# Four graph layers on one core: edge indices loaded by SyncE's DMA instead of copied by GpSimd, and inner loops aligned with hinted backward branches

### What is the reference?

```python
h = jnp.maximum(_layernorm(x), 0.0)
# layer 0, attention: 4 heads of 32
attn = leaky_relu((concat[Wh[src], Wh[dst]] * a).sum(-1), 0.2) + edge_feat @ W_e.T
ex   = exp(attn - segment_max(attn, dst)[dst])
agg  = segment_sum(ex / (segment_sum(ex, dst)[dst] + 1e-9) * Wh[src], dst)
x = x + _layer_norm(gelu(agg))
# layer 1, weighted sum
x = x + gelu(gelu(segment_sum(h[src] * edge_weight, dst)) @ W.T + b)
# layer 2, tensor product of h[src] with 9 edge harmonics over 5 paths, 32x32 weights
x = x + segment_sum(tensor_product(h[src], edge_attr_9), dst)
# layer 3, mean of the neighbours, two matmuls, then batch norm over the nodes
out = segment_sum(h[src], dst) / max(count, 1) @ W_l.T + b_l + h @ W_r.T
x = x + batch_norm(out)
```

### Which lines change?

`srci` is gone, and so is its load. `slots` is now filled by a DMA that SyncE issues for each visit straight from the `src` array in HBM (`load_slots`), with one semaphore for each of the 4 buffers; the load of visit v waits for an event of visit v - 4. GpSimd no longer reads the visit's pair into registers, copies or waits for its copy; it waits for the semaphore. SyncE therefore runs the visit loop in all four layers (before: only in the tensor product).

```diff
@@ build
-        srci = psb("srci", [P, T], I32)
@@ phase_visits
-                sp.dma_start(srci[:], src).then_inc(loaded, 16)
...
-                pe.wait_ge(loaded, 80)
+                pe.wait_ge(loaded, 64)
@@ class Visits
-    def serve(self, sp, users, turn=None):
+    def serve(self, sp, users, turn):
...
-            if turn:
-                self.page(sp, pg, turn, 0)
-
-    def page(self, eng, pg, turn, depth):
+            self.page(sp, pg, turn, 0)
+
+    def page(self, eng, pg, turn, depth, hinted=True):
...
-        with eng.Fori(0, groups - 1) as g:
+        with in_one_block(self.nc, eng, groups - 1, hinted) as g:
             for u in range(R):
                 turn(*(visit(g * R, R + u - lag) for lag in range(depth + 1)))
@@
+def load_slots(vis, sp, slots, slotted, seen, visit):
+    i, r, v = visit
+    tile, _ = vis.pair(sp, i)
+    seen.wait(sp, v - R)
+    sp.nop(nofuse=True)
+    sp.dma_start(slots[:, r * G:(r + 1) * G], vis.srcs[:, ds(tile, G)]).then_inc(slotted[r], 16)
+    return tile
@@
-def gather_rows(vis, pool, table, width, slots, rows, copied, landed, free):
+def gather_rows(vis, pool, table, width, slots, rows, slotted, landed, free):
     g = vis.nc.gpsimd
-    copied.start(pool)
     def turn(visit):
         i, r, v = visit
-        tile, _ = vis.pair(pool, i)
         for used in free:
             used.wait(pool, v - R)
-        g.tensor_copy(slots[:, r * G:(r + 1) * G], vis.srci[:, ds(tile, G)]).then_inc(copied.sem, 1)
-        copied.wait(pool, v)
+        pool.wait_ge(slotted[r], (v - r) * (16 // R) + 16)
         g.nop(nofuse=True)
         for t in range(G):
             g.indirect_dma_start(...)
@@
+def in_one_block(nc, eng, count, hinted=True):
+    return nc.Fori(0, count, engines=(eng.engine,), hint_back_edge=hinted, head_slot={eng.engine: 0})
@@ in_pairs, and every call of it in the node phases
-    with eng.Fori(0, STEPS // 2 - 1) as half:
+    with in_one_block(nc, eng, STEPS // 2 - 1) as half:
@@ phase_attention; phase_sum with ev["agg"], phase_tensor_product with ev["scaled"] in place of ev["z_"]
-                vis.serve(sp, 4)
+                vis.serve(sp, 4, lambda visit: load_slots(vis, sp, slots, slotted, ev["z_"], visit))
@@ phase_first_table, phase_last: plain loops over the steps (one shown of four)
-                with act.Fori(0, STEPS) as it:
+                with in_one_block(nc, act, STEPS) as it:
```

More of the change, by code:

```diff
@@ L177, in build @@
         baseB = psb("baseB", [P, PG])
-        phase_visits(nc, dst, src, ident, iota, dstf, srci, identf, iotaf, epsc, meta, sums, aux,
+        phase_visits(nc, dst, ident, iota, dstf, identf, iotaf, epsc, meta, sums, aux,
                      visit_base, visit_pair)
-        env = (nc, dstf, srci, identf, iotaf, epsc, meta, pairs, baseB, sums, aux, visit_base, visit_pair)
+        env = (nc, dstf, src, identf, iotaf, epsc, meta, pairs, baseB, sums, aux, visit_base, visit_pair)
         with nc.sbuf_tensor("efw", [P, STEPS * EC * G * H], F32) as efw:
@@ L191, in build, with phase_visits @@
         phase_last(env, x3, table3, WlT, WrT, bl, gamma, beta, out)
-def phase_visits(nc, dst, src, ident, iota, dstf, srci, identf, iotaf, epsc, meta, sums, aux,
+def phase_visits(nc, dst, ident, iota, dstf, identf, iotaf, epsc, meta, sums, aux,
                  visit_base, visit_pair):
@@ L293, in _ @@
                 c(v.memset(aux[0:H, :], -1e9))
-                dve.wait_ge(loaded, 80)
+                dve.wait_ge(loaded, 64)
                 c(v.tensor_copy(dstf[:], dsti[:]))
@@ L385, in __init__ @@
     def __init__(self, env, sem):
-        (self.nc, self.dstf, self.srci, self.identf, self.iotaf, self.epsc, self.meta, self.pairs, self.baseB,
+        (self.nc, self.dstf, self.srcs, self.identf, self.iotaf, self.epsc, self.meta, self.pairs, self.baseB,
          self.sums, self.aux, self.visit_base, self.visit_pair) = env
@@ L420, in page, with loop @@
             turn(*(visit(groups * R - R, R + u - lag) if lag > u else None for lag in range(depth + 1)))
-    def loop(self, eng, turn, depth=0):
+    def loop(self, eng, turn, depth=0, hinted=True):
         npages = eng.value_load(self.meta[0:1, 0:1], min_val=1, max_val=PAGES)
         with eng.Fori(0, npages) as pg:
-            self.page(eng, pg, turn, depth)
+            self.page(eng, pg, turn, depth, hinted)
             eng.drain().then_inc(self.page_done, 1)
@@ L467, in wait_landed, with in_pairs @@
     eng.wait_ge(landed[r], (v - r) * (16 * G // R) + 16 * G)
-def in_pairs(eng, turn):
+def in_one_block(nc, eng, count, hinted=True):
+    return nc.Fori(0, count, engines=(eng.engine,), hint_back_edge=hinted, head_slot={eng.engine: 0})
+def in_pairs(nc, eng, turn):
     turn((0, 0), None)
     turn((1, 1), (0, 0))
-    with eng.Fori(0, STEPS // 2 - 1) as half:
+    with in_one_block(nc, eng, STEPS // 2 - 1) as half:
         i = half * 2 + 2
@@ L545, in phase_first_table @@
 def phase_first_table(env, x, W0, W0T, aT, WeT, ef, efw, table0, sh, shx, CG):
-    nc, dstf, srci, identf, iotaf, epsc, meta, pairs, baseB, sums, aux, visit_base, visit_pair = env
+    nc, dstf, srcs, identf, iotaf, epsc, meta, pairs, baseB, sums, aux, visit_base, visit_pair = env
     with ExitStack() as ctx:
@@ L673, in turn @@
                         ins.then_inc(ev["projected"].sem, 1)
-                in_pairs(pe, turn)
+                in_pairs(nc, pe, turn)
             @block.scalar
@@ L764, in turn @@
                         assert c.n == 8, c.n
-                in_pairs(dve, turn)
+                in_pairs(nc, dve, turn)
 def phase_attention(env, efw, table0):
-    nc, dstf, srci, identf, iotaf, epsc, meta, pairs, baseB, sums, aux, visit_base, visit_pair = env
+    nc, dstf, srcs, identf, iotaf, epsc, meta, pairs, baseB, sums, aux, visit_base, visit_pair = env
     with ExitStack() as ctx:
@@ L834, in phase_attention @@
         landed = [sem(f"landed{r}") for r in range(R)]
+        slotted = [sem(f"slotted{r}") for r in range(R)]
         setup, setup_chain = sem("setup"), sem("setup_chain")
-        names = ("copied rel_ far_ wsd_ sdn_ hot_ phT_ hotT_ sd sg zs_ z_ z2_ attn_ hi_ r1_ mid_ lo_ ppT_ partsT_ "
+        names = ("rel_ far_ wsd_ sdn_ hot_ phT_ hotT_ sd sg zs_ z_ z2_ attn_ hi_ r1_ mid_ lo_ ppT_ partsT_ "
                  "cmax_ wm_ nm mnew dm_ mhi_ mr1_ mmid_ mlo_ sc mg ms_ e1_ e2_ ex msg_ weighed pagg_ aggden topT_ ptr_ num1 num2 "
@@ L848, in _ @@
             def _(sp):
-                vis.serve(sp, 4)
+                vis.serve(sp, 4, lambda visit: load_slots(vis, sp, slots, slotted, ev["z_"], visit))
             @block.gpsimd
             def _(pool):
-                gather_rows(vis, pool, table0, DW, slots, rows, ev["copied"], landed, [ev["msg_"], ev["weighed"]])
+                gather_rows(vis, pool, table0, DW, slots, rows, slotted, landed, [ev["msg_"], ev["weighed"]])
             @block.tensor
@@ L1188, in turn @@
                     weigh(2, GV)
-                vis.loop(dve, turn, 4)
+                vis.loop(dve, turn, 4, hinted=True)
 def phase_sum(env, layer, table, weights):
-    nc, dstf, srci, identf, iotaf, epsc, meta, pairs, baseB, sums, aux, visit_base, visit_pair = env
+    nc, dstf, srcs, identf, iotaf, epsc, meta, pairs, baseB, sums, aux, visit_base, visit_pair = env
     counts = weights is None
@@ L1213, in phase_sum @@
         landed = [sem(f"landed{r}") for r in range(R)]
+        slotted = [sem(f"slotted{r}") for r in range(R)]
         loaded, cleared = sem("loaded"), sem("cleared")
-        ev = {n: Event(sem(n)) for n in ("copied", "rel_", "hot_", "agg", "added", "counted")}
+        ev = {n: Event(sem(n)) for n in ("rel_", "hot_", "agg", "added", "counted")}
         with nc.Block() as block:
@@ L1221, in _ @@
                     sp.dma_start(wts[:], weights).then_inc(loaded, 16)
-                vis.serve(sp, 3)
+                vis.serve(sp, 3, lambda visit: load_slots(vis, sp, slots, slotted, ev["agg"], visit))
             @block.gpsimd
             def _(pool):
-                gather_rows(vis, pool, table, D, slots, rows, ev["copied"], landed, [ev["agg"]])
+                gather_rows(vis, pool, table, D, slots, rows, slotted, landed, [ev["agg"]])
             @block.vector
@@ L1324, in phase_tensor_product @@
         ev = {n: Event(sem(n)) for n in
-              ("copied", "rel_", "hot_", "even_", "odd_", "both_", "x1_", "made", "pfac_", "scaled", "agg", "win_", "msg_", "added")}
+              ("rel_", "hot_", "even_", "odd_", "both_", "x1_", "made", "pfac_", "scaled", "agg", "win_", "msg_", "added")}
         BLK = ((0, 128), (128, 96), (224, 128))
@@ L1334, in turn @@
                     i, r, v = visit
-                    tile, node = vis.pair(sp, i)
+                    tile = load_slots(vis, sp, slots, slotted, ev["scaled"], visit)
                     ev["scaled"].wait(sp, v - R)
@@ L1343, in _ @@
             def _(pool):
-                gather_rows(vis, pool, table, D, slots, rows, ev["copied"], landed, [ev["scaled"], ev["x1_"]])
```

(9 more changed lines are left out.)

### Where does the old version spend its time?

The page is one execution under the profiler, slowest core; times in us unless marked ns, Lnnn a source line. Parts: engine busy times, 40 slices in busy tenths (PEclk is TensorE's granted clock), DMA queues, the critical chain, the costliest instruction groups (busy, mean ns, idle before and its releaser), DMA issues. The chain is left out here.

```text
span 10650.6 us, 153766 instructions
## 1 busy us (share of the span) xinstructions
PE 5904.6 (55%) x41435; PEld 5330.5 (50%) x41747; DVE 5872.3 (55%) x17648; ACT 2457.0 (23%) x7923; POOL 6627.9 (62%) x7605
## 2 busy tenths in 40 slices
PE   5677777777613333333335777777753555555554
PEld 4555555555413333333325767777753555555553
DVE  7788888888872222222247777777763222222225
ACT  2455555555530000000032322223220000000000
POOL 1566666666417777777736777777755777777750
PEclk7788988898855555555557888888876777777775
DMA  5221212122121111111132222222222111111112
GB/s 177 55 45 44 46 44 46 45 45 46 44 69 48 48 48 48 48 48 48 48 82 59 54 54 54 54 54 54 54 71 72 48 48 48 48 48 48 49 49 62
DMA packets 366149, 586.62 MB, mean 55 GB/s; under 512 B 114774, under 2 KB 243542, under 8 KB 365852
## 3 DMA queue, kind: packets, MB, share of 16 engines
q0 software_dynamic: 227776, 500.09, 18.5%
q1 hardware_dynamic: 138076, 83.95, 2.7%
HBM read 518.23 MB, written 65.35 MB: 55 GB/s over the span
## 5 line engine op out<-in xcount | busy, mean ns | idle before, releaser
L459 POOL DMA_INDIRECT s_rows<-table,s_slots x3328 | 3173.4, 954 | 1261.7 <-issue 929.9
L1287 PE MATMUL s_pagg<-s_hot,s_rows 128*128 128x128 f32 x6656 | 1289.0, 374 | 1542.7 <-DMA s_rows<-table,s_slots 1472.2
L1287 PEld LDWEIGHTS s_pagg<-s_hot,s_rows 128*128 128x128 f32 x6656 | 1235.9, 286 | 1595.6 <-issue 1595.6
L459 POOL DMA_INDIRECT p_rows<-table,p_slots x1664 | 1594.3, 958 | 630.7 <-issue 470.0
L459 POOL DMA_INDIRECT a_rows<-table,a_slots x1664 | 1590.6, 956 | 631.2 <-issue 428.2
L1455 PE MATMUL p_pagg<-p_hot,p_prod 128*128 128x128 f32 (+1 forms) x9984 | 1506.6, 325 | 677.2 <-issue 610.2
L1455 PEld LDWEIGHTS p_pagg<-p_hot,p_prod 128*128 128x128 f32 (+1 forms) x9984 | 1471.8, 228 | 712.1 <-issue 712.1
L1263 DVE TENSOR_TENSOR sums<-sums,s_pagg 128x128 f32 x416 | 120.1, 289 | 3083.0 <-PE s_pagg L1287 3083.0
L1285 PE MATMUL s_pagg<-s_hot,s_ones 128*128 128x128 f32 x3328 | 759.6, 421 | 1058.1 <-DMA s_rows<-table,s_slots 995.6
L1285 PEld LDWEIGHTS s_pagg<-s_hot,s_ones 128*128 128x128 f32 x3328 | 708.5, 324 | 1091.5 <-issue 928.4
L1062 DVE TENSOR_REDUCE a_tmax<-a_pz 128x4 f32<-128x512 f32 x1664 | 1133.5, 685 | 31.5 <-PE a_pz L874 14.4
(11 more groups left out here) (289 smaller groups left out, 8861.1 us busy)
## 6 DMA issues: line engine op xcount, KB each, us to landing
s_rows<-table,s_slots POOLq DMA_INDIRECT x3328
a_rows<-table,a_slots POOLq DMA_INDIRECT x1664
p_rows<-table,p_slots POOLq DMA_INDIRECT x1664
x<-n_xout SPq DMA_DIRECT2D x42, 448.0 KB
table<-n_hout SPq DMA_DIRECT2D x42, 448.0 KB
t_eft<-in_ef POOLq DMA_DIRECT2D x14, 960.0 KB, 8.3
shx<-t_fac SPq DMA_DIRECT2D x14, 960.0 KB, 3.9
p_fac<-shx SPq DMA_DIRECT2D x208, 64.0 KB
```

The source lines that it names most:

```text
L459: g.indirect_dma_start(rows[:, r, t, 0:width], None, table, bass.IndirectOffsetOnAxis(slots[:, r * G + t:r * G + t + 1], 0)).then_inc(land ...
L1287: ins = pe.matmul(pagg[:, q, 0, 0:P], rows[:, r, t, :], hot[:, q, t, :], start=(t == 0), stop=(t == G - 1))
```

### How fast was the old version?

| | before |
|---|---|
| time, median of 3 runs | 10631.02 us (10623.58 to 10634.59) |
| profiled execution: time / span | 10652.23 us / 10650.6 us |
| busy over the span: PE, DVE, ACT, GpSimd | 55%, 55%, 23%, 62% |
| sum of layer 1, 3500 to 5500 us, busy: PE, DVE, GpSimd | 681.66, 513.87, 1393.96 us |
| tensor product, 5900 to 7900 us, busy: PE, DVE, GpSimd | 1452.18, 1570.95, 1440.09 us |
| sum of layer 3, 8300 to 10400 us, busy: PE, DVE, GpSimd | 1163.57, 471.91, 1462.92 us |
| attention, one group of 4 visits, 2031.25 to 2080.14 us, busy: PE, DVE, GpSimd | 34.51, 41.92, 31.26 us |

### What was expected?

GpSimd was taken to bound the two sums and tensor product, VectorE attention. Gains of 424 + 214 + 50 = 688 us, less some 10 us, took 10631 to 9953 us; predicted 9950 us, range 9850 to 10,080 us.

### Faster or slower?

The kernel now needs 6.8% less time.

| | before | after |
|---|---|---|
| time, median of 4 runs each | 10629.82 us (10623.58 to 10634.59) | 9902.56 us (9899.82 to 9919.48) |
| ratio, 95% interval | | 0.9321 (0.931 to 0.9333) |
| span of the profiled execution | 10650.6 us | 9899.5 us |
| attention, first gather to last | 2532.7 us | 2312.3 us |
| sum of layer 1 | 2260.6 us | 2082.0 us |

The account below looks back on a forecast made before the run.

Parts of the forecast that it names:

- 424 us in the three layers paced by GpSimd: Two sum layers and tensor product: start gap 0.30 instead of 0.98 us, 0.68 us less in each of 624 visits.
- 214 us in attention: VectorE's loop turn in attention: stalls of 3.43 and 1.11 us shrink, some 4.2 us back in each of 51 turns.
- 50 us in the node phases: Node phases: 18 to 20 loop turns give 2 to 3 us each, guessed from the size of attention's stall.
- 10 us for the starts: Start of each layer: the new load ahead of the first gather costs some 10 us, taken off the gains.
- the index loads give nothing by themselves: Attention: VectorE sets the pace and GpSimd waits 272.8 us for messages, so dropping its copy gains nothing by itself.
- if the hint hides the fetch: VectorE's attention loop: hinting gives back some 4.2 us a turn; if only the hint fails, time near 10,210 us.
- The way to the other side: SyncE's load lands late each visit: 2 us over 832 visits, near 11,200 us; held unlikely, chance of slower 0.02.

### Why was the prediction right, and which of its terms were not?

The kernel went from 10629.82 to 9902.56 us, 727.3 us less. The prediction said 9950 us, within 9850 to 10,080, out of three gains: 424 us in the three layers paced by GpSimd, 214 us in attention, 50 us in the node phases, less 10 us for the starts. The direction, the range and two of the mechanisms held (GpSimd's wait for its own copy, and a stall of VectorE where its loop in attention turns back); the first term was too small and the third did not exist, and the two errors went opposite ways. That they partly cancelled is luck.

**The main cause: GpSimd no longer waits for its own copy, in the layers where GpSimd sets the pace.** With the new index loads alone and the loops left plain the kernel took 10096.44 us, 0.9494 of before: 537 us of the gain. The two sums and the tensor product went from 6781.8 to 6251.7 us, 0.85 us for each of 624 visits. Most of this is the wait and not the copy: with a copy put back that nobody waits for, the three layers took only 76.9 us more, since copy and gap together took 0.36 us where the waited copy took 0.98 us. SyncE can do the work for nothing because its load runs up to four visits ahead: GpSimd waited for it five times in the whole run, 192.5 us in all, the long ones at the starts of the layers, where it stood nearly as long in the kernel before (182.2 us in all ahead of the first copies of the four layers, up to 54.8 us each).

**Where the 424 us was mis-sized.** The prediction took one visit of the timeline, 10.72 us, and changed its start from 0.98 to 0.30 us: 0.68 x 624 = 424 us. The rows of the whole execution confirm that part: in the kernel before, the copies of the three layers took 84.0 + 48.4 us and the waits behind them 321.8 + 160.7 us, 615 us in all; less 624 ordinary gaps of 0.305 us, 190 us, that is 425 us. The row for the two sums is:

```profile
POOL s_rows L459 <- POOL s_slots L454: 321.8, 416, 0.8
```

But the mean visit was not the one shown. From first gather to last the three layers took 6781.8 us, which is 10.88 us from one visit's first gather to the next one's (the 7 steps of 1.25 us that end each layer left out), and not 10.72. Two parts that this visit did not show went away too. First, ahead of the second gather of every twelfth visit the gap was 1.85 us in place of 0.30 us, 17 times in each layer: the idle time put down to "issue" was 929.9 us over 2,879 gaps in the sums and 470.0 us over 1,456 in the tensor product, 0.323 us each, and 0.305 us after, which makes 79 us. Second, a gather took 954 to 958 ns and then 947 to 948 ns, 37 us over 4,992 of them. Together 425 + 79 + 37 = 541 us, against 530 to 534 us by the extents of the layers. A mean over the stretch would have shown the missing 0.16 us a visit, though not that it would vanish.

**Attention: the total was right, the mechanism only in part.** The prediction said that VectorE sets the pace there, that the index loads give nothing by themselves, and that a stall of some 4.2 us in each of 51 turns of its loop would go, 214 us. The loads alone moved attention by 23 us, from 2532.7 to 2509.7 us, where nothing was expected, and no run shows by what; the loops alone by 212.3 us, to 2320.4 us, which is 4.2 us a turn. The stall itself was smaller. The prediction let 3.43 and 1.11 us shrink to 0.3 us, but 0.98 us stayed at the turn. With the new loads in, aligning this one loop took VectorE's idle time at this place from 300.6 to 112.5 us, 3.7 us a turn, and attention from 2509.7 to 2308.4 us, 3.9 us a turn; the rest of the gain lies elsewhere in attention and is not placed. So the 214 us came out right in part by luck. With the loads in and VectorE's attention loop the only one aligned, all others plain and unhinted, the kernel took 9895.35 us, as fast as the whole change; so it is this loop, and none of TensorE's, ScalarE's or GpSimd's. Nor is the hint needed, which the prediction took to be the cure ("if the hint hides the fetch"). Alignment without any hint gave 9901.88 us and hints without alignment 9903.53 us. The stall is tied to loading instructions: the kernel with the plain loop moved 280 packets on the instruction queue and the one with this loop aligned 31, 249 fewer in 51 turns, or 5 a turn of some 8 KB each. So the cure did not hide loads that went on being made; the loads themselves stopped. "Runtime: NRT & Kernel Launch" of the Trainium skill, in "Instruction fetch mechanics", says that a taken branch to a target outside the two blocks held forces a fetch and a stall; the 280 and 31 packets agree with a fetch at the turn.

**What stays open there.** A slot is the place of an instruction in its fetch block. The explanation that the body stalls when it crosses the end of one block was tested and fell: with its head at slot 100 the kernel took 9920.57 us and attention 2311.2 us, at slot 220 9901.83 and 2316.4 us, both without the stall. A rival was not tested.
**The node phases: 50 us expected, nothing came.** The span outside the four gather stretches was 1336.1 us before, 1338.9 after, and 1338.5 with the loops alone. This term was carried over from attention's stall without a row that showed such a stall in these phases. The 10 us allowed for the later first gathers did not show either: that span grew by 2.8 us, though GpSimd's waits at the starts grew by some 10 us, from 182.2 to 192.5.

**The way to the other side.** The strongest case against the gain was a load of SyncE that lands late in each visit, with a time near 11,200 us. It did not come: in 832 visits GpSimd waited for such a load five times. The price was also added up wrongly: 2 us in each of 832 visits are 1,664 us and end near 11,620 us; 11,200 us is what 624 visits give.

**Where the pace stands now.** The three layers run at 8 x 1.25 = 10.0 us a visit, nothing but gathers and the gap between two of them. Attention still goes by VectorE, 2141.57 us busy of 2313, and GpSimd waited 254.9 us for its messages. The two halves nearly add: the loads alone gave 537 us and the loops alone 205, 742 us in all, and both together 727.

### What carries over to other kernels?

On the engine that sets the pace, look for work whose result the same engine waits for before it can go on: here a copy of 0.2 us cost 0.98 us a visit, and unwaited it cost 0.36 us. Give it to an idle queue that can run some buffers ahead, and size the gain by the mean of the stretch and not by one clean period, since slow ones that come at longer intervals may go away with the same change. Where a long loop body shows gaps of several us with no releaser at its turn, count the instruction packets and the instructions of the body, and move or align that one loop; here the alignment of all other loops gained nothing.

### What did the runs show of the hardware that was not expected?

- One loop of VectorE, of 275 instructions, cost attention 3.9 to 4.2 us at each turn at one place in the program (3.7 us of it idle time at the turn), and nothing of it at slots 0, 100 and 220 of a block; packets on the instruction queue went from 280 to 31 with it.
- GpSimd's gap between two gathers was 0.30 us, but 1.85 us ahead of the second gather of every twelfth visit, 17 times in each layer, 51 in the three layers (79 us in all). The places are the same in every layer of the kernel before and, in attention, after the change too. In the sums and the tensor product the gap stayed with aligned and hinted loops (longest 1.9 us). It was gone from them once GpSimd no longer waited for its own copy, and did not return with an unwaited copy and a register load in each visit (longest 0.3 us). Every kernel without it there also has SyncE's loads, so no run separates the wait for the copy from those loads as what brings it out. In attention, where GpSimd also waits for messages, it is there in every kernel (longest 1.8 or 1.9 us), waited copy or not. What it is, no run shows.
